# A graph network's attention: the order of ScalarE's and VectorE's work within a step, and one register per build step

### What is the reference?

```python
# layer 1: edge attention, 8 heads of 32
q = (x @ Wq.T).reshape(n, 8, 32) / SCALING      # k, v alike, unscaled
attn = einsum('ehd,ehd->eh', k[src], q[dst]) + attn_bias
a = exp(attn - segment_max(attn, dst)[dst])
a = a / segment_sum(a, dst)[dst]
out = segment_sum(v[src] * a[:, :, None], dst) @ Wo.T
# layers 2 and 3 sum rows over the same edges:
red = segment_sum(h[edge_src] + relvectors[edge_rel], edge_dst)   # then a GRU cell
agg = segment_sum(h[src] * norm[:, None], dst)                     # graph convolution, twice
```

### What was edited?

ScalarE: in each step the copy of relation counts (`pair_tail`) goes first, then the copy of turned one-hots, then the shares of a group. VectorE: the group's carries and the run flags go behind the weighing of their step. TensorE: of the matmuls that keep it busy before a sum, two instead of five stand in step 1 of a group and eight instead of five in step 2. In the build the table's two columns become one, cell + 1 + 1024 × (cell mod 4), and the slot is taken out of the loaded register by a bitwise and.

```diff
-WARM = 5
+WARM = {1: 2, 2: 8}
...
-        kz = rows4[:, T:T + 2 * T2]
-        kz3 = kz.rearrange("p (t c) -> p t c", c=2)
+        kz = rows4[:, T:T + T2]
+        k_slot = rows4[:, T + T2:T + 2 * T2]
...                                                   # ScalarE, attention
                 joined = 0 <= g < GROUPS
+                if 0 <= s - LAG < NP:
+                    pair_tail(s - LAG)
+                if s + 1 >= 0 and s + 1 < NP:
+                    pair_turned(s + 1)
                 if joined and r == 3:
                     shares_out(g)
-                if s + 1 >= 0 and s + 1 < NP:
-                    pair_turned(s + 1)
                 if s + 3 < NP:
                     pair_onehots(s + 3)
                 if r == 4 and 0 <= g + 1 < GROUPS:
                     nodes_in(g + 1)
                 if r == 6 and 0 <= g + 1 < GROUPS:
                     nodes_out(g + 1)
-                if 0 <= s - LAG < NP:
-                    pair_tail(s - LAG)
...                                                   # TensorE, attention
-                    pair_sum(s - LAG, WARM if joined and r in (1, 2) else 0)
+                    pair_sum(s - LAG, WARM.get(r, 0) if joined else 0)
...                                                   # TensorE, build
-                        kz[:, 2 * t:2 * (t + U)], engines=[ET.PE], min_val=0, max_val=1024 * (SLOTS - 1),
+                        kz[:, t:t + U], engines=[ET.PE], min_val=0, max_val=1024 * (SLOTS - 1) + NK,
...
-                k, slot = at[2 * (t % U):2 * (t % U) + 2]
+                k, slot = at[t % U], at[t % U] & 1024 * (SLOTS - 1)
...                                                   # VectorE, attention
-                if r == 7 and 0 <= g + 1 < GROUPS:
-                    run_flags(g + 1)
                 if joined and r == 0:
                     group_scores(g)
...
                 if s < NP:
                     pair_score(s)
+                if 0 <= s - LAG < NP:
+                    pair_weigh(s - LAG)
                 if joined and r == 1:
                     group_carries(g)
-                if 0 <= s - LAG < NP:
-                    pair_weigh(s - LAG)
+                if r == 7 and 0 <= g + 1 < GROUPS:
+                    run_flags(g + 1)
...                                                   # VectorE, the build's table
-            bl(dve.tensor_scalar(kz3[:, :, 0], kf, 1.0, None, ALU.add))
-            bl(dve.tensor_copy(kz3[:, :, 1], kf))
-            bl(dve.tensor_scalar(kz3[:, :, 1], kz3[:, :, 1], SLOTS - 1, None, ALU.bitwise_and))
-            bl(dve.tensor_scalar(kz3[:, :, 1], kz3[:, :, 1], 10, None, ALU.logical_shift_left))
+            bl(dve.tensor_scalar(k_slot, b_k, SLOTS - 1, None, ALU.bitwise_and))
+            bl(dve.tensor_scalar(k_slot, k_slot, 10, None, ALU.logical_shift_left))
+            bl(dve.tensor_tensor(kz, kf, k_slot, ALU.add))
+            bl(dve.tensor_scalar(kz, kz, 1.0, None, ALU.add))
```

More of the change, by code:

```diff
@@ L1191, in _ @@
                     _, at = nc.values_load_multi_w_load_instructions(
-                        kz[:, 2 * t:2 * (t + U)], engines=[ET.PE], min_val=0, max_val=1024 * (SLOTS - 1),
-                        skip_runtime_bounds_check_because="both columns are clamped when the table is made",
+                        kz[:, t:t + U], engines=[ET.PE], min_val=0, max_val=1024 * (SLOTS - 1) + NK,
+                        skip_runtime_bounds_check_because="cells are clamped when the table is made",
                         bass_reorder=False)
-                k, slot = at[2 * (t % U):2 * (t % U) + 2]
+                k, slot = at[t % U], at[t % U] & 1024 * (SLOTS - 1)
                 pe.wait_ge(b_ev, k & 255)
```

### What does the profiler show before the change?

One profiled execution on the slowest core, in us unless ns is written; L12 is line 12 of the kernel. 1 busy time (PEld: TensorE's weight loads), 2 busy tenths in 40 slices (PEclk: granted clock), 3 DMA queues, 4 the chain that ended last, 5 costly groups with the idle time before them and its releaser, 6 DMA issues.

```text
span 3330.6 us, 48465 instructions
## 1 busy us (share of the span) xinstructions
PE 2601.1 (78%) x10361; PEld 1618.1 (49%) x10391; DVE 1921.9 (58%) x5154; ACT 943.6 (28%) x2558; POOL 1293.6 (39%) x1595
## 2 busy tenths in 40 slices
PE   1057777775897878888888877777779999989998
PEld 1034444433775655555555554333336665446654
DVE  5866666665665348888888886677750004550003
ACT  1012222221001345555555541355520003550000
POOL 0747777776552045555555540000002220003442
PEclk7568888887998989999999996678889999999998
DMA  3044432223884156676655561133325542007886
GB/s 108 0 122 108 109 107 97 100 97 110 258 257 128 49 160 161 159 164 159 163 164 162 157 138 74 58 125 127 130 89 146 144 137 60 1 1 232 266 284 220
DMA packets 311978, 443.78 MB, mean 133 GB/s; under 512 B 178514, under 2 KB 217392, under 8 KB 310998
## 3 DMA queue, kind: packets, MB, share of 16 engines
q0 software_dynamic: 100144, 332.85, 33.2%
q1 hardware_dynamic: 207640, 105.25, 11.5%
q10 hardware_dynamic: 3982, 3.24, 0.3%
HBM read 326.29 MB, written 121.27 MB: 134 GB/s over the span
## 4 chain that ended last, share of the span: by engine, by line
PE 43%; DVE 16%; issue 12%; DMA 11%; ACT 9%; POOL 7%; SPq 2%; DVEq 0%; POOLq 0%; ACTq 0%
PE PSA L989 16%; DMA tab_m<-arena,posi 7%; PE PSA L1091 5%; POOL tab_m L490 4%; PE PSA L1200 3%; PE PSA L1092 3%; PE PSA L944 3%; PE PSA L969 3%; DMA arena<-tab_m 3%; ACT ohT L736 3%; PE PSA L1202 2%; DVE work L1669 1%; ACT arena L843 1%; ACT PSA L845 1%; PE PSA L1079 1%
## 5 line engine op out<-in xcount | busy, mean ns | idle before, releaser
L533 POOL DMA_DIRECT2D arena<-tab_A x375 | 201.4, 537 | 1082.0 <-PE PSA L989 620.3
L518 POOL DMA_INDIRECT arena<-tab_kv,srci x464 | 439.0, 946 | 355.3 <-DVE work L1669 255.0
L490 POOL DMA_INDIRECT tab_m<-arena,posi x464 | 452.9, 976 | 180.1 <-DVE arena L1449 95.0
L1016 PE MATMUL PSA<-arena,ohT 128*128 x928 | 369.9, 491 | 44.6 <-DVE arena L1447 24.9
L1447 DVE TENSOR_SCALAR arena<-PSA,rec 128x256 f32<-128x256 f32 x464 | 223.9, 482 | 176.6 <-DMA tab_m<-arena,posi 165.2
L679 ACT COPY ohT<-PSA 128x128 f32<-128x128 f32 x464 | 123.0, 265 | 626.1 <-PE PSA L1007 623.0
L989 PE MATMUL PSA<-arena 128*128 128x384 f32 x1000 | 280.6, 445 | 6.9 <-DMA arena<-tab_A 6.9
L989 PE MATMUL PSA<-arena,Q 128*128 128x384 f32 (+1 forms) x1000 | 275.2, 435 | 3.0 <-DMA arena<-tab_A 2.0
L1200 PE MATMUL PSA<-S,oh 128*128 128x320 bf16 x544 | 199.6, 367 | 92.9 <-ACT PSA L845 50.7
L1091 PE MATMUL PSA<-work,S 128*128 128x280 f32 x464 | 171.7, 453 | 125.2 <-DVE work L1669 60.3
L969 PE MATMUL PSA<-arena,oh 128*128 128x256 f32 x896 | 210.0, 388 | 50.4 <-DVE oh L1472 48.6
(11 more groups left out here) (361 smaller groups left out, 4496.0 us busy)
## 6 DMA issues: line engine op xcount, KB each, us to landing
arena<-tab_A POOLq DMA_DIRECT2D x375, 320.0 KB
tab_A<-arena SPq DMA_DIRECT2D x125, 320.0 KB, 2.1
arena<-tab_m SPq DMA_DIRECT2D x224, 129.0 KB, 3.4
arena<-tab_m POOLq DMA_DIRECT2D x224, 129.0 KB
cells<-tab_m SPq DMA_DIRECT2D x544, 1.0 KB
rec<-tab_rec SPq DMA_DIRECT2D x464, 6.5 KB
tab_m<-arena,posi POOLq DMA_INDIRECT x464
arena<-tab_kv,srci POOLq DMA_INDIRECT x464
```

What stands on the lines that cost most here:

```text
L490: pool.indirect_dma_start(tab_m[0:E, :], bass.IndirectOffsetOnAxis(ap=posi[:, t:t + 1], axis=0), G[:, t % GR, :MW], None, bounds_check=E - ...
L518: pool.indirect_dma_start(arena[:, slot * KW:(slot + 1) * KW], None, tab_kv, bass.IndirectOffsetOnAxis(ap=srci[:, t:t + 1], axis=0)).then_ ...
L533: pool.dma_start(AB[:, i % NA, :], tab_A[i % NK // NB, i % NB]).then_inc(ab_in[i % NA], 16)
L1016: pe.matmul(PS[4 + r % PR][:, 0:D], ohT[:, r % 4, :], X[:, ds(tile * D, D)], start=True, stop=True).then_inc(s_("send_sel"), 1)
```

### How long did it take before?

| what | us or share |
|---|---|
| median of three runs | 3336.15 |
| profiled execution, its own time | 3332.24 |
| its span in the profile | 3330.6 |
| busy: TensorE, VectorE, ScalarE, GpSimd | 2601.1 (78%), 1921.9 (58%), 943.6 (28%), 1293.6 (39%) |
| attention, 1600 to 1700 us: TensorE, VectorE, ScalarE, GpSimd busy | 81.83, 87.76, 53.83, 57.67 of 100 |
| build, 2300 to 2400 us: TensorE, VectorE, ScalarE busy | 76.55, 75.16, 54.48 of 100 |
| granted TensorE clock in these two stretches | 1.00 and 0.83 of full speed |

### What did the forecast say?

Attention was taken as bound by a loop over ScalarE, then by VectorE, with gathers exposed by shorter steps. 3336 less 49 us in attention and 12 us in the build gave 3275 us, between 3242 and 3312.

### Faster or slower?

The edit saved 2.4% of the run time.

The kernel after takes 3258.05 us (median of four runs, 3255.96 to 3259.35), the kernel before beside it 3337.53 us: ratio 0.9764, 95% interval 0.9749 to 0.9778. The profiled execution after took 3259.15 us, its span is 3257.5 us.

| stage | before, us | after, us |
|---|---|---|
| attention, start of first to start of last add to the sums (L1689) | 769.9 (1249.6 to 2019.5) | 698.4 (1251.4 to 1949.8) |
| one group of eight steps, mean over 28 (copy of the shares, L771) | 27.22 | 24.67 |
| build, start of first to start of last matmul (L1200 to L1202) | 355.5 | 351.5 |
| from the last build matmul to the end | 853.5 | 852.8 |

The account below looks back on a forecast made before the run.

Parts of the forecast that it names:

- Two loops set the pace: Attention: ScalarE's late relation counts hold TensorE in 114 steps; counts first cuts this, leaving VectorE, 87.8 us busy of 100.
- The change aims at all four of VectorE's waits: Attention: VectorE's waits for earlier results total 60.2 us over 24 groups, 2.5 us per group; not all would be gained.
- I leave 0.8 us of new gather waits per group: Attention: shorter steps expose gathers, so 1.7 us is gained in each of 29 groups, 49 us.
- Half the loads save 0.5 us per eight steps: Build: fewer register loads less one added operation per step, net 0.3 us times 68, less some hiding, 12 us.
- The way to slower: Gathers keep attention's old period; added register operation exposes 0.06 us in 544 build steps: 3359 us; slower given 0.04.

### Why was the prediction right in its direction and low in size?

**Main cause.** ScalarE's order in a step. With ScalarE's new order alone and everything else as before the kernel went from 3336.51 to 3283.48 us (ratio 0.9840, 0.9823 to 0.9856), 47.8 us in attention of the 71.5 that the whole change takes from it; with the relation counts copied first and nothing else changed it already took 3292.11 against 3333.12 us. It is the larger of two parts, not the only one: taken out of the whole change it costs 30 us and VectorE's order 9, but VectorE's order with the split of the warming matmuls gives 43 us of attention without it. One ordinary step of the kernel before, in the timeline (start, duration, engine, line; in brackets idle time and what ended it), shows the loop:

```profile
1610.80 0.71 PE L1091 MATMUL PSA<-work,S 128*128 128x280 f32 x2 [0.60 <-ACT work L755]
...
1611.34 0.64 PE L1092 MATMUL PSA<-work,S 128*128 128x280 f32 x2
...
1612.02 0.69 ACT L736 ACTIVATE ohT<-iota_f,dstl 128x128 f32<-128x128 f32 x2 [1.09 <-PE PSA L1092]
...
1612.74 0.51 ACT L739 ACTIVATE S<-ohT,ones 128x256 f32<-128x256 f32 x1
...
1613.16 0.20 ACT L755 COPY work<-KV 128x32 f32<-128x32 f32 x1
...
1613.50 0.71 PE L1091 MATMUL PSA<-work,S 128*128 128x280 f32 x2 [0.44 <-ACT work L755]
```

ScalarE idles 1.09 us until the sum (L1091, L1092) is done, because the one-hots it makes next go into the buffer that this sum read. It makes them (L736, L739), copies the counts (L755), and only then may the next sum start, at 1613.50. The sum before this one began at 1610.80, so the loop is 2.70 us long, while VectorE's own four instructions of a plain step took 2.37 us (1607.53 to 1609.90). The counts themselves wait for nothing of this: they need a buffer freed two sums earlier. In the kernel after they are copied ahead of time:

```profile
1600.91 0.71 PE L1091 MATMUL PSA<-work,S 128*128 128x280 f32 x2
...
1601.14 0.21 ACT L755 COPY work<-KV 128x32 f32<-128x32 f32 x1
...
1602.13 0.69 ACT L736 ACTIVATE ohT<-iota_f,dstl 128x128 f32<-128x128 f32 x2 [0.51 <-PE PSA L1092]
...
1603.20 0.71 PE L1091 MATMUL PSA<-work,S 128*128 128x280 f32 x2
```

The counts (1601.14) stand ahead of the one-hots now, 2.06 us before the sum of 1603.20 that needs them. That sum follows the one of 1600.91: 2.29 us from sum to sum.

The steps of a group show what each half does (from the start of a sum to the start of the next, L1091, in each profile; us per group, mean of 24 groups):

| kernel | steps 1 and 2 | the six other steps |
|---|---|---|
| before | 9.5 | 17.7 |
| ScalarE's new order alone | 9.5 | 15.9 |
| after, VectorE's order put back | 9.5 | 15.7 |
| after, ScalarE's order put back | 8.4 | 17.4 |
| after | 8.9 | 15.7 |

ScalarE's order shortens the six other steps. VectorE's order, with the split of the warming matmuls, shortens steps 1 and 2, in which the carries and the far values are worked out.

Point by point:

- **"Two loops set the pace; taking the counts first cuts the one over ScalarE; what remains is VectorE."** Right in the main. TensorE's 114 waits for the counts are gone, and VectorE's busy share rose from 87.76 to 95.09 of 100 us. When one more VectorE instruction of 0.33 us was put into each of the 232 steps, the time rose by 46.8 us, 61% of what those instructions add up to: VectorE sets most of the pace, but not all of it. The Trainium skill advises, in "Perfetto Trace Analysis", section "Optimization Strategy", to look for the gaps on the engine one optimizes for and for what ends them. The traces bear that out: three of VectorE's four gaps went away with ScalarE's new order alone, with VectorE's own order as before.
- **"The change aims at all four of VectorE's waits": 18.2, 16.4, 14.4 and 11.2 us in 24 groups, 2.5 us each.** Right in sum: all four went, and a group went from 27.22 to 24.67 us, by 2.55. What the prediction did not say is which half removes which. With VectorE's order put back the waits for picked queries, flags and carries stayed away, and only the far values' 15.0 us in 22 groups came back; the kernel took 3267.12 us, 9 over the full change. With ScalarE's order put back it took 3288.28 us, 30 over. The two halves overlap: VectorE's order and the warming split give 43 us of attention without ScalarE's order, but VectorE's order only 17 us beside it (715.2 to 698.4, where two profiles of the same attention program lie 8 us apart).
- **"I leave 0.8 us of new gather waits per group, so 1.7 times 29, 49 us."** This is the term that was mis-sized. The waits for gathers grew by under 0.3 us per group (17.8 to 25.7 us over the stage), and attention gave 71.5 us. The 6.1 us from the first issue of a pair to its product were near the mark: in the twelve products that waited for a gather after the change (1300 to 1890 us) it was 5.3 to 7.3 us. The time that VectorE leaves them was misjudged. The prediction counted three VectorE steps of 2.35 us. In the trace before, two whole steps lie between that issue (1607.47) and that product (1613.56), those that begin at 1607.53 and 1610.78, and a step is longer than 2.35 us on average: 24.67 us for eight is 3.1 us each after the change, as the flags, scores, maxima, carries and shares of a group are worked on in some of them. Two such steps are about as long as a gather pair takes, so only a few products waited. The half us per group left over for gathers that did not wait makes 15 of the 22 us by which attention gained more than forecast; another 6 come from a fifth wait of VectorE that went too and that the sum had left out, for the turned scores (4.6 us in 24 groups).
- **"Half the loads save 0.5 us per eight steps, the added register operation takes a half of 0.05 us per step: 12 us."** The saving was right, the cost too small: this term came out at a third. The register loads of the build, before and after (duration in ns min/median/max, first and last start):

```profile
L1191 PEldq TENSOR_LOAD <-rows x68: 1101/1104/1811, 2116.2 to 2472.4; - x68
```

```profile
L1191 PEldq TENSOR_LOAD <-rows x68: 587/592/981, 2047.7 to 2399.5; - x68
```

  Sixteen registers took 1104 ns and eight take 592, a saving of 0.51 us, 35 us over 68 loads. The gap at the head of eight steps fell by less, 0.39 us. The Trainium skill ("DMA: Bandwidth & Descriptors", section "Latency and other measured facts") gives such a load a floor of about 600 ns; the eight-register load agrees with it at 592 ns. But each step got this:

```profile
L1200 PEldq ALU_OP  x544: 32/32/32, 2053.0 to 2404.4; - x182
```

  The operation itself takes 32 ns, and in the steps looked at the gap ahead of a step's weight load grew from 0.22 to 0.31 us: 0.09 us per step, where the forecast had half of 0.05. Over the stage TensorE's waits for issue at that line were 236.8 us before and 235.3 us after: the saving of the loads came back in the gaps of the other steps. The build is 4 us shorter all the same. One row that fell with it is TensorE's wait for ScalarE to clear a cell's place in PSUM (L845), from 50.7 to 17.9 us, while that for VectorE's one-hots (L1778) rose from 31.1 to 38.9; whether that is the cause was not tested. With the two columns put back alone the kernel took 3255.50 us against 3258.05, no difference that can be measured in the total.
- **The way to slower**, gathers holding attention at its old period and an exposed 0.06 us in every build step, did not happen: attention got 71.5 us shorter. The exposed register operation was real, and with 0.09 us in the steps looked at even dearer, but the loads paid it back.

Summed up: the forecast 49 + 12 became about 71.5 + 4 in the profiles. The two misses have opposite signs, 22 us too little and 8 too much, so the total (3258.05 us against 3275) lies nearer to the forecast than its larger term does, and that is luck. What the new split of the warming matmuls does beside VectorE's new order was not isolated.

### What carries over to other kernels?

On an in-order engine, ask of every instruction what it really needs, and put those that need little ahead of those that wait for the stage's last result: one 0.20 us copy behind such a wait, once in each of 232 steps, cost 41 us here. Before adding up an engine's waits by their releasers, ask why the releaser was late; several may have one cause, and the gains of two halves of a change need not add: 47.8 and 43 us of attention apart were 71.5 us together here. Packing two table values into one register pays on the load and is paid for on each use: count both on the same sequencer.

### What did the runs show of the hardware?

Loading eight registers more for TensorE's sequencer took 0.51 us, 64 ns per register, while a bitwise `and` on a register took 32 ns but lengthened the gap of its step by 0.09 us. The granted clock of TensorE in attention was 0.97 or 1.00 of full speed in stretches of 100 us before, and 1.00 in each of them from 1300 to 1800 us after, where TensorE was busy 88 to 90 us of 100 instead of 81 to 83. Over the build it was 0.84 before and 0.88 after.
